# Mask and order of work in the attention steps of a transformer block

## The diff under test

The mask product leaves the maxima tiles; VectorE adds a mask row block and takes the maximum in one instruction for each head (tensor_tensor_reduce, in place in PSUM), and the sign is turned in ScalarE's copy of the shifts. TensorE's step opens with its four projections; seven maxima tiles stand between the score tiles and four between the value products; the shifts come one output product before the last. GpSimd divides and splits group n-1 ahead of the three sums of probabilities, the reciprocals stand at tiles 1 to 4, and the rotation's sums are written in place into rot, which drops the buffer rEO. SyncE issues the operands of group n+2 before the shifts of n+1. ScalarE copies output, N, K and sums ahead of the step's exponentials. The first values tiles stand behind the first maxima.

```diff
-        self.order += [("qa", 0), ("E", 0), ("O", 0), ("N", 0), ("ckv", 0), ("kpe", 0), ("K", 0)]
-        self.order += [("V", 0, t) for t in range(TB)] + [(kind, 1) for kind in "EONK"] + [("NEG", 0)]
+        self.order += [("qa", 0), ("E", 0), ("O", 0), ("N", 0), ("ckv", 0), ("K", 0), ("kpe", 0)]
+        self.order += [(kind, 1) for kind in "EONK"] + [("NEG", 0)] + [("V", 0, t) for t in range(TB)]
...
-        names = v[0:1] + [("E", k)] * (k < GROUPS) + v[1:3] + [("O", k)] * (k < GROUPS) + v[3:4]
-        names += [("N", k), ("K", k)] * (k < GROUPS)
+        names = [(kind, k) for kind in "EONK"] * (k < GROUPS) + v
         if g == 2 and b + 1 < BATCH:
             names.append(("kpe", b + 1))
-        if m < GROUPS:
-            names.append(("NEG", m))
         if n == 0:
             names.append(("sort",))
         if w >= 0:
-            names += [("Wo", w, t) for t in range(TB)]
+            names += [("Wo", w, t) for t in range(TB - 1)]
+        if m < GROUPS:
+            names.append(("NEG", m))
+        if w >= 0:
+            names.append(("Wo", w, TB - 1))
...
-                spread(QT[0:HALF, :, :], rEO[:, 0, :], k)
-                spread(QT[HALF:ROPE, :, :], rEO[:, 1, :], k)
+                spread(QT[0:HALF, :, :], rot[:, 0, :], k)
+                spread(QT[HALF:ROPE, :, :], rot[:, 1, :], k)
...
-                if n + 1 < GROUPS:
-                    maxima(n + 1)
                 if n + 2 < GROUPS:
                     sp.wait_ge(s_st, NF * (n + 1))
                     operands(n + 2)
+                if n + 1 < GROUPS:
+                    maxima(n + 1)
...
-            pool.wait_ge(s_cst, 5)
+            g.memset(masked.ap(), 0.0).then_inc(s_cst, 1)
+            pool.wait_ge(s_cst, 6)
...
             g.affine_select(out=maskb.ap(), in_=maskb.ap(), compare_op=ALU.is_ge, fill=MASKED, base=0,
+                            pattern=[[-1, P]], channel_multiplier=1).then_inc(s_cst, 1)
+
+            g.affine_select(out=masked[:, SEQ - P:], in_=masked[:, SEQ - P:], compare_op=ALU.is_ge, fill=MASKED, base=0,
                             pattern=[[-1, P]], channel_multiplier=1).then_inc(s_cst, 1)
...
-                if k > 0:
-                    pool.wait_ge(s_qk[(k - 1) % 2], QK_DONE * ((k + 1) // 2))
-                g.tensor_tensor(out=rEO[:, 0, :], in0=rot[:, 0, :], in1=rot[:, 2, :], op=ALU.subtract).then_inc(s_rope, 1)
-                g.tensor_tensor(out=rEO[:, 1, :], in0=rot[:, 1, :], in1=rot[:, 3, :], op=ALU.add).then_inc(s_rope, 1)
+                g.tensor_tensor(out=rot[:, 0, :], in0=rot[:, 0, :], in1=rot[:, 2, :], op=ALU.subtract).then_inc(s_rope, 1)
+                g.tensor_tensor(out=rot[:, 1, :], in0=rot[:, 1, :], in1=rot[:, 3, :], op=ALU.add).then_inc(s_rope, 1)
 
             def kpe_sum(b):
                 pool.wait_ge(s_tv, pj.count["kpe", b])
@@ -341,13 +345,11 @@
                 b, gi = divmod(n, NG)
                 if n + 2 < GROUPS:
                     rope_sums(n + 2)
-                add_keys(n, 1)
                 if n > 0:
...
                     divide(n - 1)
-                add_keys(n, 2)
-                if n > 0:
                     split(n - 1)
-                add_keys(n, 3)
+                for j in range(1, TB):
+                    add_keys(n, j)
...
-                    dve.wait_ge(s_rope, 2 * k)
+                    dve.wait_ge(s_qk[(k - 1) % 2], QK_DONE * ((k + 1) // 2))
...
-                v.tensor_reduce(out=negmax[:, block_, heads[0]:heads[0] + n],
-                                in_=MX[i % 2][:, 0:n * w].rearrange("p (h k) -> p h k", h=n), axis=AX.X, op=ALU.max,
-                                negate=True).then_inc(s_nm, 1)
+                for x, h in enumerate(heads):
+                    part = MX[i % 2][:, x * w:(x + 1) * w]
+                    last = v.tensor_tensor_reduce(out=part, in0=part, in1=masked[:, SEQ - w:], scale=1.0, scalar=LOWEST,
+                                                  op0=ALU.add, op1=ALU.max, accum_out=negmax[:, block_, h:h + 1])
+                last.then_inc(s_nm, 1)
...
                 if k < GROUPS:
                     rope_E(k)
-                if fresh_values:
-                    v.tensor_copy(V[:, 1, :], tile("V", b, 1)[:, :]).then_inc(s_tv, 1)
+                    rope_O(k)
                 for f in range(NF):
+                    if f in (1, 3) and fresh_values:
+                        v.tensor_copy(V[:, f, :], tile("V", b, f)[:, :]).then_inc(s_tv, 1)
+                    if f == 8 and gi == 2 and b + 1 < BATCH:
+                        rope_kpe(b + 1)
                     if m < GROUPS:
                         neg_max(m, f)
-                    if f == 1 and k < GROUPS:
-                        rope_O(k)
-                    if f == 1 and fresh_values:
-                        v.tensor_copy(V[:, 3, :], tile("V", b, 3)[:, :]).then_inc(s_tv, 1)
                     if f in INVERT_AT and n > 0:
                         invert(n - 1, INVERT_AT.index(f))
-                if gi == 2 and b + 1 < BATCH:
-                    rope_kpe(b + 1)
+                    if f == 8 and n == 0:
+                        pick_tokens(do)
+                    if f in (9, 10) and w >= 0:
+                        add(w, f - 9)
                 if n == 0:
-                    pick_tokens(do)
                     ln1_norm(1)
                     place_tokens(do)
                 if gi == 0 and n > 0 and b + 1 < BATCH:
                     ln1_norm(b + 1)
                 if w >= 0:
-                    for t in range(TB):
-                        add(w, t)
+                    add(w, 2)
+                    add(w, 3)
...
-                a.copy(negs[:, :], ps[0:GROUP, :]).then_inc(s_ts, 1)
+                a.activation(negs[:, :], ps[0:GROUP, :], ACT.Copy, scale=-1.0).then_inc(s_ts, 1)
...
                 fresh_values = gi == 0 and n > 0
+                if n > 0:
+                    copy_out(n - 1)
+                if k < GROUPS:
+                    queries(k)
+                    keys(k)
+                if n > 0:
+                    copy_sums(n - 1)
                 exps(n, 0)
                 if fresh_values:
                     copy_tile(V[:, 0, :], "V", b, 0)
-                if n > 0:
-                    copy_out(n - 1)
                 exps(n, 1)
-                if n > 0:
-                    copy_sums(n - 1)
                 exps(n, 2)
                 if fresh_values:
                     copy_tile(V[:, 2, :], "V", b, 2)
-                exps(n, 3)
-                exps(n, 4)
-                if k < GROUPS:
-                    queries(k)
-                exps(n, 5)
-                exps(n, 6)
-                if k < GROUPS:
-                    keys(k)
-                exps(n, 7)
-                exps(n, 8)
-                exps(n, 9)
-                exps(n, 10)
+                for f in range(3, NF):
+                    exps(n, f)
...
-                    te.matmul(ps[:, x * w:(x + 1) * w], QT[0:QK, slot, block_ * P:w].bitcast(F32R),
-                              KT[0:QK, slot, 0:w].bitcast(F32R), start=(x == 0), stop=False)
-                te.matmul(ps[:, 0:n * w].rearrange("p (h k) -> p h k", h=n)[:, :, block_ * P:w], identb[:, :],
-                          maskb[:, :].unsqueeze(1).to_broadcast([P, n, P]), start=False, stop=True).then_inc(s_mx, 1)
+                    last = te.matmul(ps[:, x * w:(x + 1) * w], QT[0:QK, slot, block_ * P:w].bitcast(F32R),
+                                     KT[0:QK, slot, 0:w].bitcast(F32R), start=True, stop=True)
+                last.then_inc(s_mx, 1)
...
+                values_tile(0, t)
             for n in range(GROUPS):
                 b, g = divmod(n, NG)
                 k, m, w = n + 2, n + 1, n - 1
                 project, follow, out = k < GROUPS, m < GROUPS, w >= 0
                 fresh_values = g == 0 and n > 0
-                scores(n, 0)
-                if fresh_values:
-                    values_tile(b, 0)
                 if project:
-                    query("E", k)
-                scores(n, 1)
-                if fresh_values:
-                    values_tile(b, 1)
-                if follow:
-                    maxima(m, 0)
-                scores(n, 2)
-                if fresh_values:
-                    values_tile(b, 2)
-                if follow:
-                    maxima(m, 1)
-                if project:
-                    query("O", k)
-                scores(n, 3)
-                if fresh_values:
-                    values_tile(b, 3)
-                if follow:
-                    maxima(m, 2)
+                    for kind in "EON":
+                        query(kind, k)
+                    key(k)
+                for f in range(4):
+                    scores(n, f)
+                    if fresh_values:
+                        values_tile(b, f)
+                    if follow:
+                        maxima(m, f)
                 scores(n, 4)
-                if follow:
-                    maxima(m, 3)
```

(59 more changed lines are left out.)

## The program it belongs to

```python
x = x + _L0_attn_ref(_layernorm(x, axis=-1), L0_attn_Wqa, L0_attn_Wqb, L0_attn_Wkva, L0_attn_Wkvb, L0_attn_Wo)
...
q = x @ Wqa @ Wqb
...
scores = jnp.einsum('bnhd,bmhd->bhnm', qf, kf) * scale
mask = jnp.tril(jnp.ones((n, n), dtype=bool))
scores = jnp.where(mask[None, None], scores, jnp.finfo(scores.dtype).min)
probs = jax.nn.softmax(scores, axis=-1)
out = jnp.einsum('bhnm,bmhd->bnhd', probs, vf)
...
return out @ Wo
```

## Where the time went without the edit

| what | value |
|---|---|
| median of 3 runs | 1197.54 us (1193.03 to 1201.51) |
| the profiled execution's own time | 1186.33 us |
| its span in the profile | 1183.5 us |
| TensorE busy, of the span | 1005.6 us, 85% |
| VectorE busy | 461.7 us, 39% |
| GpSimd busy | 374.7 us, 32% |
| ScalarE busy | 315.1 us, 27% |
| first to last score product (step 0 to 15) | 57.8 to 598.6 us |
| 190 to 320 us: TensorE, VectorE, GpSimd, ScalarE busy | 116.34, 72.85, 50.37, 35.51 us of 130 |
| mean granted TensorE clock, whole run; 190 to 320 us | 0.921; 0.93 of full speed |

### One profiled run, no edit

The page is one execution under the profiler, slowest core; times in us unless marked ns, Lnnn a source line. Parts: engine busy times, 40 slices in busy tenths (PEclk is TensorE's granted clock), DMA queues, the critical chain, the costliest instruction groups (busy, mean ns, idle before and its releaser), DMA issues. The chain is left out here.

```text
span 1183.5 us, 14522 instructions
## 1 busy us (share of the span) xinstructions
PE 1005.6 (85%) x4114; PEld 536.6 (45%) x4115; DVE 461.7 (39%) x914; ACT 315.1 (27%) x596; POOL 374.7 (32%) x351
## 2 busy tenths in 40 slices
PE   4789978999789997887962999939978999999993
PEld 2345534444444453433432888723433444444441
DVE  4455435654556464444444323246355100000000
ACT  1123312223222232222223333312311232333331
POOL 2534223444334444133353000033035122222222
PEclk9899989999898998888885999959999999999997
DMA  7722144330443323444122333324267345555542
GB/s 275 165 71 61 30 98 81 66 66 22 99 84 66 66 53 70 82 102 102 70 98 89 107 119 121 124 80 160 89 216 271 133 92 94 94 94 94 94 85 35
DMA packets 50812, 118.93 MB, mean 100 GB/s; under 512 B 6160, under 2 KB 6160, under 8 KB 48976
## 3 DMA queue, kind: packets, MB, share of 16 engines
q1 hardware_dynamic: 28464, 64.10, 22.2%
q0 software_dynamic: 11216, 29.76, 11.3%
q10 hardware_dynamic: 11088, 24.52, 6.0%
HBM read 47.18 MB, written 50.07 MB: 82 GB/s over the span
## 5 line engine op out<-in xcount | busy, mean ns | idle before, releaser
L786 PE MATMUL scoresT<-QT,KT 97*128 97x128 f32 (+3 forms) x512 | 180.0, 461 | 3.5 <-DMA QT<-negs 3.5
L604 ACT ACTIVATE PT<-scoresT 128x512 f32<-128x512 f32 (+1 forms) x176 | 98.4, 559 | 242.6 <-PE scoresT L788 239.4
L462 DVE TENSOR_REDUCE negmax<-maxima 128x1 f32<-128x384 f32 (+3 forms) x176 | 111.2, 633 | 124.8 <-PE maxima L764 124.0
L1199 PE MATMUL c_H<-w,c_xT 128*128 x312 | 143.1, 601 | 0.5
L762 PE MATMUL maxima<-KT,QT 96*128 96x128 f32 (+3 forms) x256 | 90.9, 410 | 32.2 <-issue 23.1
L1254 DVE TENSOR_TENSOR c_a<-c_H,c_sil 128x256 f32<-128x256 f32 x51 | 21.6, 424 | 221.6 <-ACT c_sil L1235 221.6
L786 PEld LDWEIGHTS scoresT<-QT,KT 97*128 97x128 f32 x512 | 86.8, 201 | 45.9 <-issue 28.9
L1199 PE MATMUL c_Y<-w,c_aT 128*128 (+1 forms) x204 | 96.2, 594 | 1.8 <-ACT c_aT L1241 0.9
L275 POOL TENSOR_TENSOR rEO<-rot 128x512 f32<-128x512 f32 x16 | 20.3, 1272 | 210.6 <-DVE rot L445 210.6
L762 PEld LDWEIGHTS maxima<-KT,QT 96*128 96x128 f32 x256 | 46.5, 207 | 87.5 <-issue 69.3
L1199 PEld LDWEIGHTS c_H<-w,c_xT 128*128 128x128 f32 x312 | 56.1, 190 | 61.0 <-issue 59.7
(11 more groups left out here) (228 smaller groups left out, 1606.4 us busy)
## 6 DMA issues: line engine op xcount, KB each, us to landing
xn<-xs_c SPq DMA_DIRECT2D x39, 288.0 KB, 3.3
xs_c<-pad ACTq DMA_DIRECT2D x36, 288.0 KB, 2.5
QT<-rEO SPq DMA_DIRECT2D x32, 256.0 KB, 6.1
w<-in_w SPq DMA_DIRECT2D x8, 1024.0 KB, 5.1
xn<-xs_b SPq DMA_DIRECT2D x19, 256.0 KB, 2.6
ys_b<-xn ACTq DMA_DIRECT2D x19, 256.0 KB, 2.0
xs_b<-pad ACTq DMA_DIRECT2D x18, 256.0 KB, 3.1
w<-in_w SPq DMA_DIRECT2D x9, 512.0 KB, 3.4
```

Source lines behind the costliest of these rows:

```text
L462: v.tensor_reduce(out=negmax[:, block_, heads[0]:heads[0] + n], in_=MX[i % 2][:, 0:n * w].rearrange("p (h k) -> p h k", h=n), axis=AX.X, o ...
L604: a.activation(PT[j][:, heads[0]:heads[-1] + 1, :], ST[i % 2][:, 0:len(heads) * w].rearrange("p (h q) -> p h q", q=w), ACT.Exp).then_inc(s ...
L786: te.matmul(ps[:, x * w:(x + 1) * w], KT[0:QROW + 1, slot, j * P:(j + 1) * P], QT[0:QROW + 1, slot, j * P:], start=(x == 0), stop=False)
L1199: last = self.nc.tensor.matmul(out, l, r, start=(c == 0 and n == 0), stop=(c == chunks - 1 and n == len(terms) - 1))
```

## A guess before measuring

Attention was taken as bound by TensorE, with the vector engine busy little more than half, so moved arithmetic should hide. -18 - 24 - 10 + 20 + 12 = -20 us gave 1177 us, 8 times in 10 between 1152 and 1204.

## Timing with the edit

Run time went down by 5.0%.

The changed kernel takes 1136.51 us (median of 4 runs, 1135.68 to 1138.55), the kernel before 1195.91 us in the same comparison (median of 4, 1193.03 to 1201.51): a ratio of 0.950, 95% interval 0.9462 to 0.9539, or 59.4 us less.

What follows compares the result with a forecast made beforehand.

Steps and rivals of the forecast that it cites:

- the wait of the first maxima tile for its operands: Attention loop: 6 idle stretches there cost 23.1 us; with four projections ahead of the tile, 10 us come off.
- The output products' wait for OT_low: Attention loop: 11 waits cost 25.9 us; dividing and splitting ahead of the key sums, with early reciprocals, saves 24 us.
- The mask products: Maxima tiles of each step: 16 blocks of 0.07 us, 1.1 us a step, 18 us saved, all on the path.
- The new order of the work: Step borders: N and K wait 1.4 us a step, 20 us; layernorm work in five steps adds 12 us.
- The strongest way to the other side: 14 step borders lose 5 us each, 70 us in place of 32, giving 1216 us; slower by over 1%: 0.16.

## Looking back

### Why the prediction was wrong

It forecast faster, 1177 us with a range of 1152 to 1204, and 1136.5 us was measured. The direction and most waits were right; the gain of 59.4 us is three times the 20 us forecast. Point by point:

- **The main cause: the wait of the first maxima tile for its operands. This is the step that failed.** The prediction saw 23.1 us of waits there (a second releaser has 7.8 us more, 30.9 in all) and took off 10, since four projections would stand ahead of the tile. What sets the wait is not what TensorE does first but when SyncE issues the transfers. It had to issue the shifts, ready only at the end of a step, before the operands of the group after. In step 6 of the kernel before the last scores ended at 286.2 us and SyncE stood on the shifts until 294.0 us; five transfers then left together, and the last of them, which TensorE waited for, took 10.3 us to land. With the four others issued before, it lands in 5.2 to 5.9 us. The diff turns those two round in SyncE's loop. With that alone the kernel took 1156.5 us in place of 1191.0, 34.5 us less and over half of the whole gain, and the wait was gone although TensorE's order was the old one. With it alone undone in the changed kernel the time was 1257.0 us; there the late transfers held the rotation, which the change writes in place. The prediction does not mention it.
- **Why 31 us of waiting were worth 34.5 us, though other waits grew by 6.6 us: the clock.** TensorE ran slow behind the longest of these waits. In the kernel before, four narrow maxima products took 1.09 us right behind the wait at 308.05 us, against 0.64 us for the same four in another step. In the kernel after, the whole loop has two waits of over 2.4 us for a transfer, and behind the first of them the pair of score products takes twice its time:

```profile
495.36 2.08 PE L783 MATMUL scoresT<-QT,KT 97*128 97x512 f32 x2 [2.44 <-DMA QT<-negs]
497.23 0.31 PE L785 MATMUL scoresT<-identb,maskb 128*128 128x128 bf16 x1
```

  The normal time of the pair is 1.02 us; 2.08 is the lower of the two levels, 1.2 GHz in place of 2.4, and the granted clock is 0.50 there. The Trainium skill, page "TensorE: Matmul & The Clock Gate", section "Part 1: The HAM clock gate", says that an idle array falls to half rate and comes back once it has been busy. The trace agrees for this wait, with 0.50 of the clock for 20 us behind it and 1.00 after; other waits of the same length had no slow products behind them (last section). The sum of the prediction counted waits and no slow time behind them.

  The table takes the loop, from the first score to the last output product, apart in one trace of each kernel (us). "Waits" are TensorE's idle stretches of over 0.15 us added up, "half rate" is the time outside them for which the clock records show one half, and "rest" is the loop less the waits and less half of the half rate.

| kernel | loop | waits | half rate | rest |
|---|---|---|---|---|
| before | 561.4 | 71.3 | 85.7 | 447.2 |
| before, with SyncE's new order alone | 527.7 | 47.0 | 69.2 | 446.1 |
| before, with GpSimd's new order and the early reciprocals alone | 536.3 | 63.5 | 51.2 | 447.2 |
| before, with both | 503.0 | 38.0 | 36.9 | 446.5 |
| changed | 498.0 | 40.9 | 58.2 | 428.0 |
| changed, with the mask product put back | 501.6 | 33.7 | 42.7 | 446.5 |
| changed, with the old order of TensorE's, VectorE's and ScalarE's work | 491.7 | 41.9 | 47.0 | 426.3 |
| changed, with SyncE's old order | 617.9 | 148.1 | 91.4 | 424.1 |

  The rest is 446 to 447 us in all five kernels with the mask product and 424 to 428 in the three without. So the 63.4 us by which the loop is shorter are 30.4 us of waits, some 14 us of slow running and 19 us of products that are gone. SyncE's order alone gives 24.3 us of waits and some 8 of slow running.
- **The output products' wait for OT_low, the low part of the group's output, which GpSimd splits off.** Forecast: 24 us less, by dividing and splitting ahead of the key sums. GpSimd's order and the early reciprocals alone gave 21.9 us (1169.1 in place of 1191.0), and these waits of the loop went, as forecast. That the two numbers are near is in part luck: alone it also lengthened the operands' wait from 30.9 to 49.5 us, so that all waits fell by 7.8 us only, and some 17 us came from slow running, which the prediction had left out.
- **The mask products.** Forecast: 1.1 us a step, all of it on the path, 18 us. The size of the work was right: the products hold TensorE for 1.26 us in a step, and the rest in the table grows by 18.5 us with them. That all of it is on the path was wrong for the changed kernel: with the product put back it took 1141.6 us in place of 1136.5, and 8.6 us more in its first 14 steps. In some steps TensorE without the products only reaches the later sums earlier and waits there, up to 0.97 us, for GpSimd's sums of the keys, 8.7 us in all; and in the last two steps the kernel with the products ran 15 us less at half rate, for a reason that stays open, which hides more of them.
- **The new order of the work.** Forecast: a cost of 32 us, 20 by N and K waiting for the rotation at the step's opening and 12 by layernorm work in five steps. All these waits for the rotation together are 13.3 us, in 14 steps, so this term was some 19 us too large, nearly as much as the first is too small. New waits that the sum did not have, 8.7 us of the later sums for GpSimd and 4.9 us of the scores for the shifts, took 13.6 us. All but the new order of TensorE's, VectorE's and ScalarE's work took 1122.5 us, so this order does cost, some 14 us of net time. Its cost lies where the prediction did not look: in a start 5 us later, and in the last two steps, 20 us longer, where the clock is at 0.68 in place of 0.96. In steps 0 to 13 it gives 13.6 us back, again mostly by less slow running. How much of this belongs to the order itself is open: with the mask product put back, in the same order, the last two steps took 62.1 us in place of 67.2, with a third less running at half rate.
- **The strongest way to the other side** was that the step's opening loses 5 us each time, because the shifts land late and the vector engine comes late to E. It did not come up with the diff as it is. With SyncE's old order in the changed kernel the opening lost 7.8 us a step, 109.6 us in 14 steps, but by another mechanism: the rotation waited for the operand transfers.

SyncE's order, which the prediction left out, and GpSimd's gave 34.5 and 21.9 us when each was made alone, 56.4 of 59.4; with both the kernel took 1143.9 us in the median of four runs that lay 18 us apart, against 1195.3 before. The mask on VectorE and the rotation in place brought it from there to 1122.5 us, and the new order from 1122.5 to 1136.5. The rotation in place was not taken apart from the mask, and what the mask is worth depends on the kernel around it: 5 us by the medians in the changed kernel, up to 21, together with the rotation in place, in the kernel that has the two orders alone. That the measured time lies near the sum of the two orders alone is so because the rest nearly cancels.

### What to carry to other kernels

When a wait reads "issue" or names a transfer, look at when the transfer was issued and what stood ahead of it in that queue's program order. A small transfer that is ready late, in front of large ones that could go early, holds them all, and they then crowd each other. Price a wait of TensorE with the slow products behind it, and check the first and last turns of a loop by themselves: they lack the work that covers a wait in the others. And where a change has several parts, the best one may be a part of it: here all but the new order was 1.2% faster than the whole.

### What the runs showed of the hardware

- A stretch at half rate can begin inside a wait, and what lies in the wait costs nothing. The wait in the kernel before from 301.62 to 308.05 us (window, length, PE busy, PEld busy, DVE busy, ACT busy, POOL busy, granted clock, DMA share, GB/s):

```profile
299.00:303.80 4.80, 2.62 (x8) 0.88 (x6) 2.74 (x6) 2.15 (x4) 3.06 (x3) 1.00 1.05 130
303.90:308.00 4.10, 0.00 (x0) 0.00 (x0) 0.00 (x0) 0.00 (x0) 0.96 (x1) 0.50 1.04 240
308.00:314.10 6.10, 6.05 (x14) 3.56 (x15) 1.56 (x3) 0.60 (x1) 0.00 (x0) 0.50 0.24 94
314.20:320.00 5.80, 5.80 (x25) 3.11 (x24) 4.60 (x8) 2.67 (x5) 2.48 (x2) 1.00 0.00 0
```

  In the loop of that kernel 17.0 of the 102.7 us at half rate lie in waits. The records and the slow products match: in the kernel after, the products are slow from 495.36 to about 515.5 us, and the granted clock is 0.50 from 495.4 to 515.7 us.
- The length of a wait alone did not decide what came behind it. In the kernel after, a wait of 2.44 us (to 495.36 us) had 20 us of slow products behind it, one of 1.84 us (to 285.32 us) had some 3 us of them from 287.1 us on, and two of 2.66 and 2.65 us (to 188.80 and 315.38 us) had none: the next pair of score products took 1.02 us each time. What tells these apart is open.
- Operand transfers of 512 KB land in 10.3 us when 1.5 MB are issued within 4.3 us, and in 5.2 us where that one is issued alone, 7 us behind the others. Other transfers of the kernel were under way in both cases.
- The masked maximum on VectorE takes 0.32, 0.44, 0.55 and 0.70 us in the mean for 128, 256, 384 and 512 columns, and each comes with a read of the accumulator of 0.14 us that the program does not name: 1250 instructions on VectorE in place of 914.
